# Feature attention: units pair by pair, the first maxima turned in two parts, another order of scores

**Profile.** How to read it: one execution, slowest core, us unless ns; L and a number is a source line. 1 busy time by engine, 2 the same in 40 slices (tenths; PEclk the granted TensorE clock), 3 DMA queues, 4 the chain that set the end, 5 groups by cost and what they waited for, 6 DMA issues and landing times.

```text
span 1072.2 us, 18452 instructions
## 1 busy us (share of the span) xinstructions
PE 982.0 (92%) x7228; PEld 694.7 (65%) x7228; DVE 525.7 (49%) x1264; ACT 321.7 (30%) x620; POOL 233.5 (22%) x322
## 2 busy tenths in 40 slices
PE   5888999989999999969765899999959999999999
PEld 4776599546667666658644799999823434354477
DVE  5786523445344353455376121212158787748541
ACT  4672133242121221214310211112114566743100
POOL 5431442420000000003520222222152443400000
PEclk9996999999999999999995899999967999999999
DMA  9103033221011010026002766666320300020000
GB/s 286 46 2 109 11 98 95 83 61 31 15 40 40 26 41 6 12 88 216 1 24 78 287 235 213 222 225 221 133 65 27 158 2 1 1 79 0 1 15 25
DMA packets 39996, 88.95 MB, mean 83 GB/s; under 512 B 4712, under 2 KB 27592, under 8 KB 36584
## 3 DMA queue, kind: packets, MB, share of 16 engines
q1 hardware_dynamic: 32520, 73.60, 20.0%
q0 software_dynamic: 4080, 11.15, 3.7%
q10 hardware_dynamic: 3312, 3.02, 0.8%
HBM read 76.35 MB, written 11.40 MB: 82 GB/s over the span
## 4 chain that ended last, share of the span: by engine, by line
PE 79%; DVE 11%; DMA 3%; issue 2%; ACT 2%; POOL 2%; SPq 1%; DVEq 0%; ACTq 0%; POOLq 0%
PE bank L358 25%; PE bank L1323 10%; PE bank L1342 7%; PE bank L1667 6%; PE bank L2389 5%; PE bank L2435 3%; PE bank L2414 3%; PE bank L2859 3%; PE bank L1313 3%; PE bank L1678 2%; PE bank L1643 2%; PE bank L2453 1%; PE bank L2865 1%; DVE big L2244 1%; DMA big<-yg,big 1%
## 5 line engine op out<-in xcount | busy, mean ns | idle before, releaser
L358 PE MATMUL bank<-XNT,big 128*128 128x512 f32 x296 | 135.0, 606 | 1.5 <-ACT XNT L1481 0.8
L1323 PE MATMUL bank<-big 128*128 128x128 f32 x1012 | 118.5, 277 | 0.1
L1323 PEld LDWEIGHTS bank<-big 128*128 128x128 f32 x1012 | 116.5, 194 | 0.6 <-issue 0.5
L2389 PE MATMUL bank<-big,xs 32*128 32x512 f32 x256 | 88.6, 733 | 12.6 <-DVE xs L285 10.6
L358 PEld LDWEIGHTS bank<-XNT,big 128*128 128x128 f32 x296 | 54.8, 192 | 63.2 <-issue 59.6
L274 POOL TENSOR_TENSOR rstd<-ve,half 128x1 f32<-128x1 f32 x48 | 27.8, 582 | 299.4 <-DVE ve L268 299.2
L2244 DVE TENSOR_REDUCE big<-bank 128x2 f32<-128x512 f32 x128 | 82.0, 685 | 20.7 <-PE bank L2389 20.1
L1342 PE MATMUL bank<-big 128*128 (+1 forms) x368 | 87.3, 380 | 1.1 <-DVE big L1108 0.7
L1101 DVE TENSOR_TENSOR big<-big,bank 128x640 f32<-128x640 f32 x23 | 18.9, 822 | 136.7 <-ACT big L1211 136.7
L2335 ACT ACTIVATE big<-bank 128x1024 f32<-128x1024 f32 x64 | 64.9, 1024 | 39.9 <-PE bank L2414 39.6
L1342 PEld LDWEIGHTS bank<-big 128*128 128x128 f32 (+1 forms) x368 | 66.4, 191 | 8.9 <-issue 1.9
(11 more groups left out here) (358 smaller groups left out, 1638.9 us busy)
## 6 DMA issues: line engine op xcount, KB each, us to landing
big<-m_gu SPq DMA_DIRECT2D x23, 1408.0 KB, 6.0
big<-m_d SPq DMA_DIRECT2D x8, 768.0 KB
big<-a_qk SPq DMA_DIRECT2D x16, 256.0 KB, 3.0
yg<-big ACTq DMA_DIRECT2D x23, 128.0 KB, 2.0
big<-m_gu SPq DMA_DIRECT2D x8, 352.0 KB
big<-a_o SPq DMA_DIRECT2D x16, 128.0 KB, 2.1
xn<-XNT SPq DMA_DIRECT2D x8, 256.0 KB, 2.1
big<-f_keys SPq DMA_DIRECT2D x1, 2048.0 KB, 10.8
```

The lines of the kernel that those rows point to most:

```text
L358: ins = e.matmul(out, a, b, start=start and n == 0, stop=stop and n == len(pairs) - 1)
L1323: ins = e.matmul(gu[:, n if n <= WHOLE else n + 1], gu_slot[s % SLOTS][:, c:c + P], xgT[s % 2][:, kb, :], start=kb == 0, stop=kb == KB - 1)
L2389: e.matmul(bank[:, step_bank(step), :], k.xs[t % 2][q, b * P:(b + 1) * P], cm[t % 2][q, 2 * jp:2 * jp + 2].rearrange("p j n -> p (j n)"), ...
```

**Starting point.**

- time before, median of 3 runs: 1075.37 us (1074.51 to 1078.58)
- the profiled execution, its own time: 1073.97 us
- its span in the trace: 1072.2 us
- busy over the span: PE, VectorE, ScalarE, GpSimd: 982.0, 525.7, 321.7, 233.5 us
- the stage: first score matmul, first start of the last one: 786.8 us, 920.0 us
- PE waiting for the stage's first normalised rows: 10.6 us
- `scores` matmuls in the whole stage (L2389): 88.6 us busy
- reductions of scores (L2244): 82.0 us busy, 20.7 us idle before them
- mean granted TensorE clock from 790 to 800, 800 to 810, 810 to 820, 820 to 830 us: 0.67, 0.65, 0.52, 0.97

**Task.**

```python
def _L3_xattn_ref(q, k, v):
    N_HEAD = 8
    b, d, m = q.shape
    c = v.shape[1]
    h = N_HEAD
    qh = q.reshape(b * h, d // h, m)
    kh = k.reshape(b * h, d // h, -1)
    vh = v.reshape(b * h, c // h, -1)
    scale = 1.0 / jnp.sqrt(jnp.asarray(d // h, dtype=q.dtype))
    qk = jnp.einsum('bdm,bdn->bmn', qh, kh) * scale
    sm = jax.nn.softmax(qk, axis=-1)
    ret = jnp.einsum('bmn,bcn->bcm', sm, vh)
    return ret.reshape(b, c, m)
...
x = x + _L3_xattn_ref(_layernorm(x, axis=-1), ctx_2048, ctx_2048)
```

**Patch.** Within a tile the units now go through both halves of the features for the first pair of heads, then for the second (`halves`). For tile 0 the maxima of the first pair are turned, copied and spread when 8 score steps are reduced, from a tile of their own (`nm_first`) into the bank of the values, and those of the second pair follow later. Four units of score steps run ahead of the first turned unit; the rest are dealt out by `scores_ahead`, and after unit 5 as many steps have been issued as before. The maxima of tile 1 are turned at the end of unit 3 rather than in unit 2, and at unit 4 the values of unit 3 come ahead of the turned scores. GpSimd and VectorE have their lists reordered to match.

```diff
@@ -2092,7 +2092,7 @@
     GT = P // G
     UNITS = 4
     NU = UNITS * NT
-    AHEAD, FRONT = UNITS + 2, UNITS + 1
+    AHEAD = UNITS + 2
     LAST = NU - AHEAD
     STEPS = 4
     WIDE = STEPS * UNITS
@@ -2100,13 +2100,17 @@
     NTB, OB = TB + 2, TB + 3
     A_, B_ = 0, 1
     at0, done0 = 8 * l, LOADED + 8 * l
-    masks0 = k.count_masks(10)
+    masks0 = k.count_masks(11)
     A, B = Arena(k.big[:, 3384:16200], 16200 - 3384), Arena(k.late, 8800)
     cr, sel = A.take(NT, 2, D), A.take(4, P)
     tm = [A.take(J, D) for _ in (0, 1)]
     xm = [B.take(J, D) for _ in (0, 1)]
     cm = [B.take(J, D) for _ in (0, 1)]
     nm = [A.take(2, P) for _ in (0, 1)]
+    nm_first = A.take(2, P)
+
+    def maxima_of(t, jp):
+        return nm_first if t == 0 and jp == 0 else nm[t % 2]
     nT = [A.take(D) for _ in (0, 1)]
     cv = [A.take(KB, GT, R) for _ in (0, 1)]
     pt = [B.take(RG, 2, D) for _ in (0, 1)]
@@ -2130,7 +2134,7 @@
         e.wait_ge(S[name], start[name] + n)
 
     def halves(u):
-        return u // UNITS, u % UNITS // 2, u % 2
+        return u // UNITS, u % 2, u % UNITS // 2
 
     def step_bank(step):
 
@@ -2139,9 +2143,16 @@
     def last_in_bank(step):
         return max((s for s in range(step) if step_bank(s) == step_bank(step)), default=-1)
 
-    def units_ahead(u):
-
-        return [n for n in ((FRONT, AHEAD) if u == 0 else (u + AHEAD,)) if n < NU]
+    def scores_ahead(u):
+
+        first = STEPS * UNITS + sum(sum(counts_ahead(v)) for v in range(u))
+        before, after_ = counts_ahead(u)
+        steps = [divmod(s, STEPS) for s in range(first, min(first + before + after_, STEPS * NU))]
+        return steps[:before], steps[before:]
+
+    def counts_ahead(u):
+
+        return {0: (0, 0), 1: (0, 4), 2: (2, 4), 3: (2, 4), 4: (2, 6), 5: (2, 6)}.get(u, (2, 2))
 
     def pair_banks(u, pair):
 
@@ -2149,8 +2160,12 @@
             return TB + strips(pair)[0]
         return (4, 2, 0)[(2 * (u - LAST) + (pair == A_)) % 3]
 
-    def maxima_bank(t):
-        return spare_bank(UNITS * t - 2, NTB)
+    def maxima_bank(t, part=1):
+        return VB if t == 0 else spare_bank(UNITS * t - 2, NTB)
+
+    def turns_made(t):
+
+        return t + 2
 
     def result_bank(t):
         return spare_bank(UNITS * (t + 1) + 1, OB)
@@ -2181,9 +2196,9 @@
             e.tensor_tensor(xm[t % 2], bc(k.xs[t % 2][:, :], 1, J), bc(k.strip8[:, :], 2, D), ALU.mult)\
                 .then_inc(S["xm"], 1)
 
-        def less(t):
+        def less(t, pairs=(0, 1)):
             after(e, "xm", t + 1)
-            for jp in (0, 1):
+            for jp in pairs:
                 after(e, "tm", 2 * t + jp + 1)
                 both = xm[t % 2][:, 2 * jp:2 * jp + 2]
                 e.tensor_tensor(both, both, tm[t % 2][:, 2 * jp:2 * jp + 2], ALU.add).then_inc(S["less"], 1)
@@ -2200,22 +2215,23 @@
                     ins = e.tensor_copy(places(t % 2)[:, kb * G:(kb + 1) * G, j, 2 * G * j:2 * G * j + G], src[:, :, j])
             ins.then_inc(S["cv"], 1)
 
-        for p in (0, 1):
-            e.memset(nm[p], 0.0).then_inc(k.masks, 1)
+        for n in (nm_first, *nm):
+            e.memset(n, 0.0).then_inc(k.masks, 1)
         after(e, "ld", 16)
         keys(0)
         ln_rstd_pool(e, k, at0, 0)
         ln_rstd_pool(e, k, at0 + 1, 1)
         queries(0)
-        keys(1)
-        queries(1)
         for p in (0, 1):
             for j in (0, 1):
                 e.memset(places(p)[:, :, j, 2 * G * (1 - j):2 * G * (2 - j)], 0.0).then_inc(k.masks, 1)
                 e.memset(places(p)[:, :, j, 2 * G * j + G:2 * G * j + 2 * G], 1.0).then_inc(k.masks, 1)
         values(0)
+        keys(1)
+        less(0, (0,))
+        queries(1)
+        less(0, (1,))
         values(1)
-        less(0)
         for t in range(2, NT):
             keys(t)
             ln_rstd_pool(e, k, at0 + t, t % 2)
@@ -2238,10 +2254,10 @@
             t, b, jp = halves(u)
             step = STEPS * u + r
             if t >= 2 and u % UNITS == 0 and r == 0:
-                after(e, "nt_ps", t - 1)
+                after(e, "nt_ps", turns_made(t - 2))
             after(e, "s_ps", step + 1)
             c = r * R + 2 * G * (1 - jp)
-            e.tensor_reduce(nm[t % 2][:, b, c:c + 2 * G:G],
+            e.tensor_reduce(maxima_of(t, jp)[:, b, c:c + 2 * G:G],
                             k.bank[:, step_bank(step), :].rearrange("p (j n) -> p j n", j=2), AX.X, ALU.max,
                             negate=True).then_inc(S["mx"], 1)
 
@@ -2260,11 +2276,13 @@
         def rest(u, half):
 
             t, n = divmod(u, UNITS)
-            if half == 1 and u < UNITS:
-                x_of(u + 4)
+            if u == 0:
+                x_of(2 + half)
+            if half == 1 and UNITS - 1 <= u < UNITS + 3:
+                x_of(u + 1)
             if n == 0 and half == 0 and t + 2 < NT:
                 ln_stats_dve(e, k, ch, t + 2, t % 2)
-            if n == 1 and half == 0 and t + 2 < NT:
+            if (n, half) == ((2, 1) if t == 0 else (1, 0)) and t + 2 < NT:
                 norm(t + 2)
             if n == 2 and t > 0:
                 inverse(t - 1, half)
@@ -2281,21 +2299,18 @@
                 k.front[6]["combine"](t)
                 e.wait_ge(k.x_tile, done0 - NT + t + 1)
 
-        e.wait_ge(k.masks, masks0 + 2)
+        e.wait_ge(k.masks, masks0 + 3)
         x_of(0)
         ln_stats_dve(e, k, ch, 0, 0)
         x_of(1)
         norm(0)
         ln_stats_dve(e, k, ch, 1, 1)
-        for u in range(FRONT):
+        for u in range(UNITS):
             for r in range(RG):
                 top(u, r)
-            if u == 0:
-                norm(1)
-        x_of(2)
-        x_of(3)
+        norm(1)
         for u in range(NU):
-            ahead = [(n, r) for n in units_ahead(u) for r in range(RG)]
+            ahead = sum(scores_ahead(u), [])
             for half in (0, 1):
                 for n, r in ahead[half * len(ahead) // 2:(half + 1) * len(ahead) // 2]:
                     top(n, r)
@@ -2311,14 +2326,14 @@
     def act(e):
         e.sem_inc(k.xt_sb, NT)
 
-        def maxima(t):
-            after(e, "nt_ps", t + 1)
+        def maxima(t, part=1):
+            after(e, "nt_ps", turns_made(t) if part else 1)
             if t > 0:
                 after(e, "tm", 2 * t)
-            e.copy(nT[t % 2], k.bank[:, maxima_bank(t), 0:D]).then_inc(S["nm"], 1)
+            e.copy(nT[t % 2], k.bank[:, maxima_bank(t, part), 0:D]).then_inc(S["nm"], 1)
 
         def placed(t, jp):
-            after(e, "nm", t + 1)
+            after(e, "nm", turns_made(t) if t > 0 or jp else 1)
             if t >= 2:
                 after(e, "less", 2 * (t - 2) + jp + 1)
             for j in (2 * jp, 2 * jp + 1):
@@ -2347,17 +2362,23 @@
                 after(e, "v_sb", t)
             e.copy(od, k.bank[:, result_bank(t), :]).then_inc(S["od"], 1)
 
-        maxima(0)
+        maxima(0, 0)
         placed(0, 0)
-        placed(0, 1)
         for u in range(NU):
             t = u // UNITS
             more = t + 1 < NT
             exps(u, ((0, B_),))
-            if u % UNITS == 2 and more:
+            if u == 0:
+                maxima(0)
+            if u % UNITS == 2 and more and t > 0:
                 maxima(t + 1)
             exps(u, ((1, A_),))
-            if u % UNITS == 2 and more:
+            if u == UNITS - 1:
+                maxima(1)
+                placed(1, 0)
+            if u == 0:
+                placed(0, 1)
+            if u % UNITS == 2 and more and t > 0:
                 placed(t + 1, 0)
             if u % UNITS == 3 and more:
                 placed(t + 1, 1)
@@ -2394,11 +2415,13 @@
             t, nb, jp = halves(u)
             if u % UNITS == 0 and pair == B_:
                 after(e, "less", 2 * t + 1)
-            if u % UNITS == 1 and pair == B_:
+            if u == 0 and pair == B_:
+                after(e, "mx", max(s for s in range(WIDE) if step_bank(s) in range(TB, TB + RG)) + 1)
+            if u % UNITS == 2 and pair == B_:
                 after(e, "less", 2 * t + 2)
             if u < LAST:
-                if u % UNITS == 3 and pair == B_ and t + 1 < NT:
-                    after(e, "nm", t + 2)
+                if u % UNITS == 3 and pair == B_ and 0 < t < NT - 1:
+                    after(e, "nm", turns_made(t + 1))
                 if u % UNITS == 2 and t > 0 and pair == B_:
                     after(e, "od", t)
                 if u > 0:
@@ -2415,12 +2438,12 @@
                                xm[t % 2][q, 2 * jp:2 * jp + 2].rearrange("p j n -> p (j n)"), start=True, stop=True)
             ins.then_inc(S["t_ps"], 1)
 
-        def turn_maxima(t):
-            after(e, "mx", STEPS * UNITS * (t + 1))
+        def turn_maxima(t, part=1):
+            after(e, "mx", STEPS * (UNITS * t + (UNITS if part else 2)))
             if 0 < t < NT - 1:
-                after(e, "ex", 2 * UNITS * t - 3)
+                after(e, "ex", 2 * UNITS * t - (1 if t == 1 else 3))
             for b in (0, 1):
```

(29 more changed lines are left out.)

**Predicted.** The prediction took a chain, not TensorE, to bound the start of feature attention. Of 5 us gained at the first turned unit and about 10 at the second, about 4.5 us would stay after VectorE's limit: 1071 us, 1066 to 1077.

**Outcome.** The edit cost 0.9% of the run time.

The changed kernel takes 1086.36 us (1084.69 to 1088.65), the kernel before 1076.46 us in the same measurement. The ratio is 1.009, 95% interval 1.0071 to 1.0109: slower by 0.9%, about 10 us, where 1071 us with 1066 to 1077, a gain of about 4.5 us, had been forecast.

The account below looks back on a forecast made before the run.

Parts of the forecast that it names:

- The first turned unit 5 us earlier: Start of feature attention: maxima released after 8 reductions let PE turn unit 0 near 797.6 us instead of 802.8.
- The second unit about 10 us earlier: Start of feature attention: the second turned unit, at about 813 us before, gains about 10 us.
- From there on the same 48 score steps, bound by VectorE, with some 4 us of idleness, the sort of unit 5 near 832: Through unit 5: reductions and other VectorE work end at 828 us earliest, 832 with idling; unit 5's sort was at 834.80.
- A wait of 1 to 2 us at unit 4 from the later turning of tile 1's maxima: At unit 4: the second maxima are turned later than before, costing a wait of 1 to 2 us.
- The clock up near 810 through denser work: TensorE's clock, still at half at 820 us before, rises near 810 through denser work from 799, paying for part.
- The strongest other way: half clock beyond 820, PE 6 us behind, 1081 us: Waits at units 0, 1 and 4 keep half clock beyond 820 us; about 1081 us; slower was given 0.11.

**Why the prediction was wrong.**

**The main cause.** A gain of about 4.5 us was forecast, and the kernel became 10 us slower. A score step is a small matmul on one row strip that VectorE then reduces to maxima; a turned step computes such scores again once the maxima are there; a unit has four of each. The change starts the second turned unit 12 us earlier by taking twelve score steps off the front of TensorE's list and dealing them out among units 1 to 5, and there they cost more than in front. With these twelve steps put back behind unit 0 (and one row normalisation with them), the rest of the change kept, the kernel took 1078.2 us instead of 1086.4 (ratio to before 1.002 instead of 1.009), and VectorE's waits for scores up to the end of unit 5 fell from 17.7 to 12.1 us. In the traces the changed kernel is 12.3 us ahead of that one when the second turned unit starts and 7.4 us behind it when the seventh does: late, the twelve steps cost 19.7 us, in front 12.8.

About half of the loss is a clash of row strips. A score step and a turned step each use 32 of TensorE's rows, a strip. In the traces, at 1.2 GHz, four of them on four different strips ran side by side in 2.0 us, while two pairs on the same two strips ran one after the other in about 3.7 us. The new dealing shifted the score steps by two, so that in units 1 and 3 they stood on the strips of the turned steps beside them. With the same number of late steps, but each unit beginning on strip 0 again, the kernel took 1081.6 us (1.0046). Brought into units 1 to 5 with nothing late, the clash cost 21 us. At half clock a half unit of values, two score and two turned steps took 4.73 us with it and 3.0 without. The Trainium skill, page "TensorEngine Tiling (Array Packing)", section "When to Use Tiling", says that a contraction of 32 rows allows row tiling four ways; the traces agree, with four steps on four strips in 2.0 us, and show that it takes four different strips.

The other half, 1.0046 against 1.002, is what late steps cost without a clash. The intervals overlap a little, so its size is uncertain; the traces say 55.1 against 51.0 us up to unit 6. A unit's turned steps leave room beside them for four score steps, and one beyond these runs without a turned step at its side and waits until VectorE has emptied one of three PSUM banks. Behind unit 0 the twelve took 12.8 us, 1.07 each. With the aligned dealing, units 4 and 5, with eight extra steps, took 22.0 us against 11.5 without them, 1.3 each, at a mean clock of 0.77. In the changed kernel the same two units with the same steps took 19.2 us at 0.87, or 1.0 each, no more than in front. So why late steps cost more stays open: that it is the lower clock fits these rows (up to unit 6 the mean is 0.69 with the aligned dealing and 0.73 with the steps in front) but was only argued. With four of the twelve steps behind unit 0 and eight late in units 2 and 5, none on a strip in use, the kernel stood at 1.0037, between the two and not to be told from either.

Point by point:

- *The first turned unit 5 us earlier.* Right: 11.2 us behind the stage's start instead of 16.0, 4.8 us. The way from the eighth reduction to it took 4.2 us where 3.8 had been reckoned; at its end it waited for further reductions to free banks.
- *The second unit about 10 us earlier.* Right in kind: 14.4 instead of 26.4, 12 us.
- *From there on the same 48 score steps, bound by VectorE, with some 4 us of idleness, the sort of unit 5 near 832.* This is the step that failed. The sum took VectorE's work as the limit, 39 us (39.1 measured), and put its waits at 4 us, though the kernel before already had 8.9. They were 17.7. The forecast counted steps and reductions and never placed a score step beside a turned one: which strip each used, and that TensorE, taking its list in order, holds back everything behind a step that waits for a bank (in the changed kernel the second unit's fourth score step waited 0.8 us for one, until 810.44, and the values of the first unit behind it started at 812.44). The sort of unit 5 came at 844.4.
- *A wait of 1 to 2 us at unit 4 from the later turning of tile 1's maxima.* It was there, 1.7 us (with the twelve steps put back unit 4 took 5.65 us, and 3.98 with that turning, too, back in unit 2), but it did not show in the time: the kernels with and without it stood at 1.002 and 1.0015.
- *The clock up near 810 through denser work.* Wrong. It rose at about 815.7, where before it rose for good at about 820.6, and fell again from 826 to about 832.8. Averaged up to unit 6 it was 0.74 against 0.73 before, so by its mean it gave back nothing and took nothing either.
- *The strongest other way: half clock beyond 820, PE 6 us behind, 1081 us.* The side was right, but not the mechanism, and the size was too small: the clock was full from 815.7 to 826, and its mean was no lower than before. The clock does take part where strips clash in every unit: with the clash brought into units 1 to 5 it stayed at half for 26.35 us in which PE was shown as always busy.
- *Order and first maxima in two parts.* Without the dealing they are worth nothing that can be measured: 1.0015 (0.9998 to 1.0031) with the twelve steps behind unit 0, the turning of tile 1 in its old place and only these two left. The first turned unit starts 4.8 us earlier there, but the same extra steps follow it and unit 1 still starts where it did. With the late dealing they are worth a good deal: without them that kernel took 1098.3 us instead of 1086.4.

**What to carry to other kernels.**

Starting a consumer early is not a gain if the producer's work that stood ahead of it must be done a little later in the same engine's list; ask what that work runs beside in its new place. Where small matmuls share TensorE by row strips, write down the strip of every entry in the order of issue, and keep to different strips what stands side by side: a shift by two entries with no change in the amount of work cost about 4.7 us here, and 21 us where it lasted five units. And when the end of a fill is bounded by one engine's work, take its waits from the trace before as the least that it will have, not from an ideal order.

**What the runs showed of the hardware.**

A busy TensorE was not enough for the full clock. With score steps on the strips of the turned steps in units 1 to 5, PE is shown busy for 26.35 of 26.35 us, and the granted clock was 0.50 throughout; without it, 12.61 of 12.61 us busy, the clock rose to 1.00 within the first 5 us. In the first at most two of four strips worked at a time, in the second up to four. The Trainium skill, page "TensorE: Matmul & The Clock Gate", section "Part 1: The HAM clock gate (the "warmup" mystery)", has a busy engine released to 2.4 GHz; the first run differs from that, and the measurement decides. Which difference between the two stretches decides it was not tested by itself.
